# Cross-attention, FFN and attention in one kernel: other queues, engines and order in the part that fills the pipeline

## The diff under test

Loads go out on two queues: ScalarE issues the keys of batch 0, wk and wv; SyncE begins with wq and x, and issues wo, w1 and w2 ahead of the x of batch 1. V of batch 0 is projected after q, into another bank. w1 and w2 are rounded by ScalarE in four pieces each, ahead of the first step, and their differences are made by GpSimd in four pieces each. wo is split by VectorE before the split of q. The difference of x is made in four pieces, and keys are rounded by ScalarE in every step.

```diff
@@ sync
-            sp.dma_start(wk[:, :, :], wk_d).then_inc(kv_weights_loaded, 16)
-            load_early_keysT(0)
-            sp.dma_start(wv[:, :, :], wv_d).then_inc(kv_weights_loaded, 16)
             sp.dma_start(wq[:, :, :], wq_d).then_inc(wq_loaded, 16)
             for c in range(CHUNKS):
                 sp.dma_start(xT[0][:, c, :], xT_d[0, :, c, :]).then_inc(first_x_loaded[c], 16)
             sp.dma_start(pair_rows[:, :], pair_rows_d).then_inc(masks_loaded, 16)
             sp.dma_start(max_rows[:, :], max_rows_d).then_inc(masks_loaded, 16)
+            sp.dma_start(wo[:, :], wo_d).then_inc(wo_loaded, 16)
+            sp.dma_start(w1T[:, :, :], w1T_d).then_inc(w1_loaded, 16)
+            sp.dma_start(w2T[:, :, :], w2T_d).then_inc(w2_loaded, 16)
             sp.dma_start(ident[:, :], ident_d).then_inc(small_loaded, 16)
-            sp.dma_start(wo[:, :], wo_d).then_inc(small_loaded, 16)
...
             load_x(1, 1)
-            sp.dma_start(w1T[:, :, :], w1T_d).then_inc(ffn_loaded, 16)
             sp.wait_ge(v_mm, 1)
             load_early_keysT(1)
             load_late_keysT(0)
-            sp.dma_start(w2T[:, :, :], w2T_d).then_inc(ffn_loaded, 16)
@@ gpsimd
-                nc.gpsimd.tensor_tensor(xT_lo[:, :, :], xT[p][:, :, :], xT_hi[:, :, :].bitcast(fp32), SUB).then_inc(x_split, 1)
-                pool.wait_ge(x_split, n)
+                for c in range(CHUNKS):
+                    nc.gpsimd.tensor_tensor(xT_lo[:, c, :], xT[p][:, c, :], xT_hi[:, c, :].bitcast(fp32), SUB).then_inc(x_split, 1)
+                pool.wait_ge(x_split, CHUNKS * n)
...
+                if not has_late:
+                    for c in range(CHUNKS):
+                        pool.wait_ge(w1_rounded, c + 1)
+                        nc.gpsimd.tensor_tensor(w1T_lo[:, c, :], w1T[:, c, :], w1T_hi[:, c, :].bitcast(fp32), SUB).then_inc(w1_split, 1)
+                    pool.wait_ge(w1_split, CHUNKS)
                 if has_early and has_next:
                     split_x(a + 1, p)
                 if not has_late:
-                    pool.wait_ge(ffn_loaded, 32)
-                    nc.gpsimd.tensor_copy(w2T_hi[:, :, :], w2T[:, :, :]).then_inc(w2_split, 1)
-                    pool.wait_ge(w2_split, 1)
-                    nc.gpsimd.tensor_tensor(w2T_lo[:, :, :], w2T[:, :, :], w2T_hi[:, :, :].bitcast(fp32), SUB).then_inc(w2_split, 1)
-                    pool.wait_ge(w2_split, 2)
+                    for c in range(CHUNKS):
+                        pool.wait_ge(w2_rounded, c + 1)
+                        nc.gpsimd.tensor_tensor(w2T_lo[:, c, :], w2T[:, c, :], w2T_hi[:, c, :].bitcast(fp32), SUB).then_inc(w2_split, 1)
+                    pool.wait_ge(w2_split, CHUNKS)
@@ scalar
+            act.dma_start(early_keysT[:, :, :], ctxT_d[0]).then_inc(early_keysT_loaded, 16)
+            act.dma_start(wk[:, :, :], wk_d).then_inc(wk_loaded, 16)
+            act.dma_start(wv[:, :, :], wv_d).then_inc(wv_loaded, 16)
             act.wait_ge(wq_loaded, 16)
...
             round_k(0)
+            stack_q(0)
             copy_v(0, first_batch=True)
-            stack_q(0)
+            act.wait_ge(w1_loaded, 16)
+            for c in range(CHUNKS):
+                nc.scalar.copy(w1T_hi[:, c, :], w1T[:, c, :]).then_inc(w1_rounded, 1)
+            act.wait_ge(w2_loaded, 16)
+            for c in range(CHUNKS):
+                nc.scalar.copy(w2T_hi[:, c, :], w2T[:, c, :]).then_inc(w2_rounded, 1)
...
+                if has_late:
+                    round_keys()
+                if has_early:
                     round_attn(0)
                     round_attn(1)
@@ vector
             split_k(0)
+            split_wo()
             split_q(0)
...
                 if has_late:
                     x2(0)
-                    round_keys()
                     x2(1)
-                else:
-                    split_wo()
-                    split_w1()
                 merge_heads()
@@ tensor
-            pe.wait_ge(kv_weights_loaded, 32)
+            pe.wait_ge(wk_loaded, 16)
             project_k(0, first_batch=True)
-            project_v(0, first_batch=True)
             pe.wait_ge(wq_split, 2)
             project_q(0, range(CHUNKS), first_batch=True)
+            pe.wait_ge(wv_loaded, 16)
+            project_v(0, first_batch=True)
```

More of the change, by code:

```diff
@@ L132, in cross_attention_ffn_attention @@
         masks_loaded = sem("masks_loaded")
-        kv_weights_loaded = sem("kv_weights_loaded")
+        wk_loaded = sem("wk_loaded")
+        wv_loaded = sem("wv_loaded")
+        wo_loaded = sem("wo_loaded")
         wq_loaded = sem("wq_loaded")
         small_loaded = sem("small_loaded")
-        ffn_loaded = sem("ffn_loaded")
+        w1_loaded = sem("w1_loaded")
+        w2_loaded = sem("w2_loaded")
         first_x_loaded = [sem(f"first_x_loaded{c}") for c in range(CHUNKS)]
@@ L148, in cross_attention_ffn_attention @@
         wo_split = sem("wo_split")
+        w1_rounded = sem("w1_rounded")
+        w2_rounded = sem("w2_rounded")
         w1_split = sem("w1_split")
@@ L349, in copy_v @@
                     act.wait_ge(pv_mm, 2 * n)
-                halves = early[0][0:KEYS, 0:PROJ].rearrange("k (pair odd d) -> k pair odd d", odd=2, d=HEAD_DIM)
+                bank = late[0] if first_batch else early[0]
+                halves = bank[0:KEYS, 0:PROJ].rearrange("k (pair odd d) -> k pair odd d", odd=2, d=HEAD_DIM)
                 pairs = v_ones[:, :, :].rearrange("k (pair odd) c -> k pair odd c", odd=2)
@@ L383, in relu @@
                     if first and c == 0:
-                        act.wait_ge(small_loaded, 16 * 4)
+                        act.wait_ge(small_loaded, 16 * 3)
                     if c >= 2 or not first:
@@ L419, in part_evens, with round_keys @@
                     nc.scalar.activation(even_numer[:, :], evens[:, :], ACT.Identity, scale=pair_rows[:, 0:1]).then_inc(even_numer_done, 1)
+                def round_keys():
+                    act.wait_ge(keys_loaded[p], 16 * (pair + 1))
+                    nc.scalar.copy(keys_hi[:, :], keys[p][:, :]).then_inc(keys_rounded, 1)
                 def round_attn(half):
@@ L472, in split_wo @@
             def split_wo():
-                dve.wait_ge(small_loaded, 16 * 4)
+                dve.wait_ge(wo_loaded, 16)
                 nc.vector.tensor_copy(wo_hi[:, :], wo[:, :]).then_inc(wo_split, 1)
@@ L504, in round_x @@
                     nc.vector.tensor_copy(xT_hi[:, :, :], xT[p][:, :, :]).then_inc(x_rounded, 1)
[L506 to L515, removed]
                 def maxima(i):
@@ L689, in project_q @@
                 if not first_batch and 0 in chunks:
-                    pe.wait_ge(x_split, n)
                     pe.wait_ge(numer_done, n)
@@ L694, in project_q @@
                         pe.wait_ge(first_x_split, c + 1)
+                    else:
+                        pe.wait_ge(x_split, CHUNKS * (n - 1) + c + 1)
                     last = three_passes(odds[:, :], [((wq_hi[:, c, :], wq_lo[:, c, :]), (xT_hi[:, c, :], xT_lo[:, c, :]))],
@@ L710, in project_v @@
                     pe.wait_ge(x1_done, CHUNKS * (n - 1) + 1)
+                bank = late[0] if first_batch else early[0]
                 for c in range(CHUNKS):
-                    last = nc.tensor.matmul(early[0][0:KEYS, 0:PROJ], early_keysT[:, c, :], wv[:, c, :],
+                    last = nc.tensor.matmul(bank[0:KEYS, 0:PROJ], early_keysT[:, c, :], wv[:, c, :],
                                             start=c == 0, stop=c == CHUNKS - 1)
                 last.then_inc(v_mm, 1)
-            pe.wait_ge(kv_weights_loaded, 32)
+            pe.wait_ge(wk_loaded, 16)
             project_k(0, first_batch=True)
-            project_v(0, first_batch=True)
             pe.wait_ge(wq_split, 2)
             project_q(0, range(CHUNKS), first_batch=True)
+            pe.wait_ge(wv_loaded, 16)
+            project_v(0, first_batch=True)
             def step(pair, p, has_late=True, has_early=True, first=False, has_next=True):
@@ L730, in rank @@
                         pe.wait_ge(k_built, 2 * a + 2)
-                        pe.wait_ge(v_copied, a + 1)
+                        if has_late:
+                            pe.wait_ge(v_copied, a + 1)
                     if t == 0:
@@ L748, in transpose_maxima @@
                     if not has_late:
-                        pe.wait_ge(small_loaded, 16 * 4)
+                        pe.wait_ge(small_loaded, 16 * 3)
                     pe.wait_ge(max_done, HEADS * (a + 1))
@@ L765, in weigh_values @@
                 def weigh_values(odd):
+                    if not has_late:
+                        pe.wait_ge(v_copied, 1)
                     for j in range(PAIRS):
@@ L782, in up @@
                 def up(f):
-                    if first and f == 0:
-                        pe.wait_ge(w1_split, 2)
                     if f < 2 and not first:
@@ L790, in up @@
                     for c in range(CHUNKS):
+                        if first and f == 0:
```

(3 more changed lines are left out.)

## The computation

```python
Qh, Kh, Vh = x @ W_q, ctx @ W_k, ctx @ W_v           # split into 8 heads of 16
attn = softmax(Qh Kh^T / 4)                          # per head
X = x + (attn Vh) @ W_o
h = relu(X @ w1.T + b1)
X2 = h @ w2.T + b2 + X
out = X2 + softmax(X2 ctx^T) ctx                     # second attention, one head of 512
```

## Where the time went without the edit

| | |
|---|---|
| time, median of 3 runs | 727.69 us (727.28 to 731.56) |
| span of the profiled execution | 729.7 us |
| TensorE (PE) busy | 697.9 us, 96% |
| VectorE (DVE) busy | 545.0 us, 75% |
| ScalarE (ACT) busy | 368.9 us, 51% |
| GpSimd (POOL) busy | 213.3 us, 29% |

### Profiler output for the unedited kernel

The page is one execution under the profiler, slowest core; times in us unless marked ns, Lnnn a source line. Parts: engine busy times, 40 slices in busy tenths (PEclk is TensorE's granted clock), DMA queues, the critical chain, the costliest instruction groups (busy, mean ns, idle before and its releaser), DMA issues.

```text
span 729.7 us, 10819 instructions
## 1 busy us (share of the span) xinstructions
PE 697.9 (96%) x3708; PEld 565.2 (77%) x3708; DVE 545.0 (75%) x833; ACT 368.9 (51%) x759; POOL 213.3 (29%) x135
## 2 busy tenths in 40 slices
PE   4569999999999999999999999999999999999996
PEld 4347787878878787887878788787878878787786
DVE  4986887767788777778877777887777788774823
ACT  4436365654636565463656546365654636565321
POOL 1631333332133333213333331333323133330200
PEclk9579999999999999999999999999999999999998
DMA  8110040310404021040402203040220404020011
GB/s 309 50 31 42 14 143 1 89 69 14 142 13 142 0 88 67 13 142 13 142 0 90 66 13 142 10 145 0 85 71 13 142 8 148 1 84 2 28 45 57
DMA packets 20835, 48.83 MB, mean 67 GB/s; under 512 B 2768, under 2 KB 8016, under 8 KB 18640
## 3 DMA queue, kind: packets, MB, share of 16 engines
q1 hardware_dynamic: 20816, 48.58, 19.9%
HBM read 31.79 MB, written 16.78 MB: 67 GB/s over the span
## 4 chain that ended last, share of the span: by engine, by line
PE 92%; DVE 4%; issue 1%; ACT 1%; DMA 1%; POOL 0%; SPq 0%; DVEq 0%; POOLq 0%
PE late L683 17%; PE late L684 17%; PE late L685 17%; PE late L840 8%; PE early L762 4%; PE early L743 4%; PE early L683 3%; PE early L685 3%; PE early L684 3%; PE odds L683 2%; PE odds L685 2%; PE odds L684 2%; PE evens L770 2%; PE odds L770 2%; PE evens L705 2%; PE early L712 2%
## 5 line engine op out<-in xcount | busy, mean ns | idle before, releaser
L331 POOL TENSOR_TENSOR x1T_lo<-x1T,x1T_hi 128x512 fp32r<-128x512 f32 x64 | 82.8, 1324 | 203.9 <-ACT x1T_hi L427 203.9
L310 POOL TENSOR_TENSOR xT_lo<-xT,xT_hi 128x2048 fp32r<-128x2048 f32 x15 | 69.2, 4612 | 233.3 <-DVE xT_hi L504 233.3
L683 PE MATMUL late<-x1T_hi,w1T_hi 128*128 128x512 f32 x256 | 103.3, 404 | 0.4 <-POOL x1T_lo L331 0.3
L684 PE MATMUL late<-x1T_lo,w1T_hi 128*128 128x512 f32 x256 | 101.6, 397 | 0.0
L685 PE MATMUL late<-x1T_hi,w1T_lo 128*128 128x512 f32 x256 | 101.3, 396 | 0.0
L526 DVE TENSOR_TENSOR hT_lo<-hT,hT_hi 128x512 fp32r<-128x512 f32 x64 | 44.0, 687 | 75.0 <-ACT hT_hi L388 75.0
L683 PE MATMUL late<-hT_hi,w2T_hi 128*128 128x512 f32 (+1 forms) x248 | 98.7, 398 | 0.0
L685 PE MATMUL late<-hT_hi,w2T_lo 128*128 128x512 f32 (+1 forms) x248 | 97.2, 392 | 0.0
L684 PE MATMUL late<-hT_lo,w2T_hi 128*128 128x512 f32 (+1 forms) x248 | 96.9, 391 | 0.0
L387 ACT ACTIVATE hT<-late,b 128x512 f32<-128x512 f32 x64 | 44.0, 688 | 95.7 <-PE late L685 95.3
L522 DVE TENSOR_REDUCE neg_max<-early 128x4 f32<-128x480 f32 x128 | 75.1, 650 | 2.7 <-PE early L743 2.2
(11 more groups left out here) (135 smaller groups left out, 1399.9 us busy)
## 6 DMA issues: line engine op xcount, KB each, us to landing
outT_dram<-outT SPq DMA_DIRECT2D x64, 256.0 KB, 2.2
xT<-xT_dram SPq DMA_DIRECT2D x15, 1024.0 KB, 6.5
early_keysT<-ctxT_dram SPq DMA_DIRECT2D x16, 240.0 KB, 3.1
late_keysT<-ctxT_dram SPq DMA_DIRECT2D x16, 240.0 KB, 2.5
keys<-ctx_dram SPq DMA_DIRECT2D x16, 240.0 KB, 3.5
xT<-xT_dram SPq DMA_DIRECT2D x4, 256.0 KB, 6.5
x2T<-w1T_dram SPq DMA_DIRECT2D x1, 1024.0 KB, 8.5
outT<-w2T_dram SPq DMA_DIRECT2D x1, 1024.0 KB, 11.6
```

The costliest lines, as they stand in the source:

```text
L310: nc.gpsimd.tensor_tensor(xT_lo[:, :, :], xT[p][:, :, :], xT_hi[:, :, :].bitcast(fp32), SUB).then_inc(x_split, 1)
L331: nc.gpsimd.tensor_tensor(x1T_lo[:, c, :], x1T[:, c, :], x1T_hi[:, c, :].bitcast(fp32), SUB).then_inc(x1_split, 1)
L683: nc.tensor.matmul(out, w_hi, m_hi, start=first and n == 0, stop=False)
L684: nc.tensor.matmul(out, w_hi, m_lo, start=False, stop=False)
```

## On the chip

Faster: a run takes 0.95% less time than it did.

The kernel after takes 721.8 us (median of 4 runs, 721.52 to 724.33), the kernel before beside it 728.24 us (727.28 to 731.56). The ratio is 0.9905, with a 95% interval from 0.9884 to 0.9926: faster by about 0.95%. Timed again beside other kernels the ratio was 0.9902 (0.9882 to 0.9921), 722.63 us against 729.07 us.

The account below looks back on a forecast made before the run. TensorE was taken as busy over the whole span, so only the filling part, its end set by VectorE, could gain: -7.3 - 1.2 + 0.5 + 0.5 + 0.5 = -7.0 us, perhaps more, so 720.3 us, between 717 and 724.5 us.

Parts of the forecast that it names:

- Merge sooner by 7.3 us, since w1 and wo leave VectorE: First step, batch 0: VectorE's merge of heads moves from 39.58 to about 32.3 us, -7.3 us, later work moving with it.
- Divisions held by about 0.5 us: After the first merge: GpSimd's differences, ending near 36 us, may hold VectorE's divisions, about +0.5 us.
- The strongest way to no gain: Filling part: GpSimd's twelve pieces hold VectorE's merge and divisions, 4 us twice, giving 728 us; no separate chance given.
- Loads on two queues 1.2 us sooner, wo ahead of the split of q 0.5 us later: Start: first x about 1.2 us sooner with wk, keysT and wv on another queue; wo before split_q costs some 0.5 us.
- Clock, 0.5 us, as V behind q leaves TensorE idle longer ahead of q: Start, ahead of q: TensorE idles longer, so its clock may rise later, +0.5 us.
- some more from the shorter low-clock stretch: Filling part: a shorter stretch at low clock perhaps gains something beyond the -7.0 us sum, taking the forecast to 720.3 us.
- Roundings of w1 and w2 on ScalarE, hidden: Ahead of stack_maxima: eight ScalarE roundings of about 0.65 us each, nearly all hidden in its idle time.
- Keys on ScalarE, 0: Steady steps: rounding keys on ScalarE changes nothing, as TensorE stays full there.

## Afterwards

### Why the prediction was right, and where its reading was short

The main cause of the gain is that VectorE no longer stands behind GpSimd's long operations on the chain to the first merge of heads. In the kernel before, the merge of batch 0 started at 39.58 us, though its inputs were there at 32.3 us; the four operations in front of it (both halves of wo, both of w1) took 0.42, 4.92, 2.91 and 6.47 us, 14.7 us in all. Two of them, and GpSimd's operation beside the second, in the timeline of before:

```profile
24.95 0.42 DVE L474 CAST wo_hi<-wo 128x512 fp32r<-128x512 f32 x1
...
29.84 2.23 POOL L320 CAST w2T_hi<-outT 128x2048 fp32r<-128x2048 f32 x1
30.25 2.91 DVE L508 CAST w1T_hi<-x2T 128x2048 fp32r<-128x2048 f32 x1
```

The work in them is about 4.6 us: 0.42 us; 0.69 us, as other 128x512 differences took on VectorE; and 1.21 and 2.29 us, measured with GpSimd idle beside them. From 24.95 us on, that would have ended at about 29.6 us, in time. The rest is waiting. With GpSimd's differences and copy cut into 512-column pieces, and every operation of VectorE left where it was, the merge started at 31.69 us and the time fell by 3.9 us. With GpSimd's block of w2 moved behind the filling chain, and nothing else, it started at 34.25 us and the time fell by 3.1 us. In the kernel after, VectorE had nothing left to do in front of the merge and waited 7.05 us for TensorE.

A shared port would explain this; the runs show the holding, not the port. The Trainium skill, "SBUF — State Buffer", section "Who interferes with whom", says that a VectorE instruction with two SBUF inputs, or a copy in its two-port mode, and a GpSimd instruction that reads SBUF exclude each other for the whole instruction, whoever starts first. The traces agree: wo_lo, begun 0.23 us after GpSimd's 4.60 us difference, ended 0.55 us after it (25.41 + 4.92 against 25.18 + 4.60), about the 0.69 us of its own work. The same page of the Trainium skill says that reductions do not contend on this chip; they took 4.61 us for eight both with GpSimd idle (before) and with it busy beside them for 4.96 us (after).

Point by point:

- **Merge sooner by 7.3 us, since w1 and wo leave VectorE.** It came 7.47 us sooner in one profile and 6.76 us in another. The size was right. The reason given named GpSimd for the long durations, but credited the gain to moving the work. With the work on w1 and w2 alone moved, in pieces, the time fell by 5.5 us, with GpSimd's pieces alone by 3.9 us, the whole change by 6.9 to 7.1 us (by the ratios 0.9905 and 0.9902): two remedies for one wait, which do not add.
- **What the move of w1 and w2 added to the pieces.** With pieces alone, GpSimd was stretched (8.50 us for x instead of 4.99) and still at w2 until 40.65 us; the two divisions took 1.02 and 1.01 us on the chain instead of 0.36 and 0.44, and from the merge to the products with wo it took 9.62 us instead of 7.54. With ScalarE rounding w2 and GpSimd taking w1 ahead of x, GpSimd ends at 35.26 us, before the first division at 37.46 us. The whole change took 722.63 us, the pieces alone 725.46 us. In the traces, those 2.1 us and another 1.7 us on the way from the first product with wo to the next step, whose twelve products with wo ran at the low clock with the pieces alone, stand against a merge 1.1 us later. The 1.7 us may be chance, as the low clock came there in other kernels too.
- **Divisions held by about 0.5 us.** Not in the kernel after, for that reason. The strongest way to no gain, that the pieces would hold merge and divisions for 4 us twice (728 us), did not come: the merge took 0.75 us beside w2T_lo, and pieces of 1.3 us cannot hold for 4.6 us. With w1 and w2 put back, one division was held to 1.31 us.
- **Loads on two queues 1.2 us sooner, wo ahead of the split of q 0.5 us later.** The prediction counted x as the fourth load; it was the fifth, behind wq too. The first rounding of x started at 6.83 instead of 8.85 us, but the projection of K then waited for wk until 7.22 us, and q for later pieces of x until 9.70 us. Maxima started at 19.29, 19.26, 19.83 and 18.51 us in the four kernels with the old loads, at 17.95 us with the new loads and wo back in the step, and at 18.78, 18.66 and 18.65 us with wo ahead of q. From the means (19.22, 17.95, 18.70) the new loads, together with V behind q, brought about 1.3 us and wo took back about 0.75 us. Both terms were near; the old loads spread by 1.3 us, so neither is exact. The time does not resolve the wo split (0.9913 without it, 0.9902 and 0.9905 with it). The queues, the place of V and the order of the loads were not tried apart.
- **Clock, 0.5 us, as V behind q leaves TensorE idle longer ahead of q.** Not lost ahead of q, which ended sooner (13.5 instead of 14.9 us), but of such a size elsewhere: in one profile the last six products with wo ran at 0.43 instead of 0.23 us, in the other the weighing of values took 3.40 instead of 2.57 us. The prediction's "some more from the shorter low-clock stretch" did not show between the merge and the next step: 17.5 us in before, 18.0 and 17.5 us in after.
- **Roundings of w1 and w2 on ScalarE, hidden.** Right: the eight took 4.36 us, and ScalarE then waited 2.13 us for TensorE before it stacked the maxima.
- **Keys on ScalarE, 0.** Right: TensorE was busy for 42.00 of 42 us in a steady stretch before and after. The rounding of keys took 3.7 us (median) on VectorE and 0.62 us on ScalarE, and only GpSimd waited for it (37.0 us in 16 times in before), never TensorE.

The prediction of 720.3 us, in a range from 717 to 724.5 us, was 1.5 us low against 721.8 us. Its terms add up to -7.0 us, and the ratios give -6.9 and -7.1 us. Of the 1.5 us, 0.4 are the unmeasured "some more" and 0.5 are the kernel before, which took 728.24 us beside after and not 727.69 us; what is left is less than runs of one kernel differ by (721.52 to 724.33 us). Its terms up to the merge (-7.3, -1.2, +0.5 for wo, +0.5 for the clock) place it at 32.1 us; it came at 32.11 us in one profile and, with a slower weighing of values, at 32.82 us in the other. That the sum hits so closely is in part luck: the 0.5 us for divisions did not come, and a loss of 0.5 us to the clock came in another place than the one named.

### What to carry to other kernels

When a VectorE operation takes a multiple of what its size costs elsewhere in the same trace, look at what GpSimd does beside it before moving the work: if it ends about its own time after GpSimd's operation does, GpSimd held it. Cutting GpSimd's work into short pieces lets VectorE in but stretches GpSimd, so look for the next VectorE operation that its tail will meet (here the divisions). And parts that cure the same wait do not add: 5.5 us and 3.9 us alone made 7 us together, not 9.4.

### What the runs showed of the hardware that was not expected

In these traces VectorE got in between two back-to-back GpSimd pieces, and the one that lost most was then GpSimd: four pieces of x took 4.99 us with VectorE idle and 7.88 or 8.50 us with w1 on VectorE beside them. A difference with two SBUF inputs was itself not much delayed there (w1T_lo 3.25 us against 2.29 us alone).

Roundings on VectorE in the steady steps are held in the same way: one begun at 414.90 us took 3.72 us and ended 0.29 us after GpSimd's difference of x (413.72 + 4.61), and the last, at 706.2 us with GpSimd idle, took 0.42 us. The row of the rounding of keys in the kernel before (duration ns min/median/max, first and last start us):

```profile
L515 DVE CAST keys_hi<-keys x16: 416/3717/3803, 74.0 to 706.2; 120x512 fp32r<-120x512 f32 x16
```

and in the kernel after:

```profile
L441 ACT CAST keys_hi<-keys x16: 618/619/620, 70.6 to 696.5; 120x512 fp32r<-120x512 f32 x16
```

The second queue did not bring what it carries sooner: wk, issued at 0.75 us on the one queue, was there 2.7 us later before; on ScalarE's queue, issued second at 1.19 us behind the keys, it took 6.0 us. It had wq and x beside it on the other queue there; what cost it the time was not tried apart.
